# Decoder kernel: an expert stage that opens with one pair of batches, and a reordered end of self-attention

**Profile.** One profiled execution on the slowest core, in us unless ns is written; L12 is line 12 of the kernel. 1 busy time (PEld: TensorE's weight loads), 2 busy tenths in 40 slices (PEclk: granted clock), 3 DMA queues, 4 the chain that ended last, 5 costly groups with the idle time before them and its releaser, 6 DMA issues.

```text
span 1574.3 us, 31040 instructions
## 1 busy us (share of the span) xinstructions
PE 1341.1 (85%) x12432; PEld 970.2 (62%) x12432; DVE 1223.7 (78%) x2489; ACT 920.0 (58%) x1831; POOL 302.0 (19%) x261
## 2 busy tenths in 40 slices
PE   4586999999988788989966779999999797789886
PEld 2465777777766655544445567777777575445443
DVE  1887899999875766777668769999998758667775
ACT  4563677777754555654463537777777455365543
POOL 0010453232431010000001024341423210100000
PEclk9897999999999888999998869999999997899999
DMA  9910111011000000000010001110101000000001
GB/s 300 283 40 2 47 51 48 28 42 31 28 24 1 11 1 1 2 1 2 1 27 1 1 20 47 46 41 28 48 25 28 18 1 1 1 1 2 1 1 28
DMA packets 79071, 51.71 MB, mean 33 GB/s; under 512 B 5969, under 2 KB 76522, under 8 KB 78673
## 3 DMA queue, kind: packets, MB, share of 16 engines
q1 hardware_dynamic: 74832, 41.62, 8.9%
q0 software_dynamic: 4096, 8.11, 1.8%
HBM read 19.00 MB, written 31.00 MB: 32 GB/s over the span
## 4 chain that ended last, share of the span: by engine, by line
PE 68%; DVE 23%; ACT 5%; issue 3%; SPq 1%; DMA 1%; DVEq 0%; ACTq 0%
PE PS L1192 8%; PE PS L887 8%; DVE arena L2108 5%; DVE xs L2268 5%; PE PS L1234 4%; PE PS L846 3%; PE PS L830 3%; PE PS L874 3%; PE PS L895 2%; PE PS L665 2%; PE PS L926 2%; PE PS L505 2%; PE PS L903 2%; DVE xs L1751 2%; PE PS L856 2%
## 5 line engine op out<-in xcount | busy, mean ns | idle before, releaser
L1672 ACT ACTIVATE arena<-PS 128x512 f32<-128x512 f32 x256 | 138.4, 593 | 147.3 <-PE PS L1192 147.3
L2268 DVE TENSOR_REDUCE xs<-PS 128x4 f32<-128x1024 f32 x128 | 156.1, 1224 | 63.8 <-PE PS L1181 63.8
L1192 PE MATMUL PS<-arena 32*128 32x256 f32 x1024 | 144.4, 400 | 27.4 <-DVE xs L2268 25.6
L1181 PE MATMUL PS<-arena 32*128 32x256 f32 x1024 | 141.1, 412 | 7.9 <-DVE xs L2268 5.7
L1192 PEld LDWEIGHTS PS<-arena 32*128 32x128 f32 x1024 | 91.8, 185 | 87.5 <-issue 82.7
L2436 POOL TENSOR_SCALAR arena<-arena 128x512 f32<-128x512 f32 x56 | 83.2, 1486 | 323.3 <-ACT arena L1506 323.3
L887 PE MATMUL PS<-arena 128*128 128x128 f32 (+1 forms) x1024 | 127.9, 278 | 12.8 <-DVE arena L2108 12.8
L887 PEld LDWEIGHTS PS<-arena 128*128 128x128 f32 x1024 | 119.1, 191 | 25.1 <-DVE arena L2108 24.8
L2108 DVE TENSOR_TENSOR arena<-PS,consts 128x1024 f32<-128x1024 f32 x64 | 78.4, 1225 | 42.7 <-PE PS L874 42.7
L1510 ACT ACTIVATE arena<-arena 128x512 f32<-128x512 f32 x64 | 40.4, 631 | 111.6 <-POOL arena L2436 89.9
L1181 PEld LDWEIGHTS PS<-arena 32*128 32x128 f32 x1024 | 85.1, 189 | 13.0 <-issue 9.8
(11 more groups left out here) (269 smaller groups left out, 3482.3 us busy)
## 6 DMA issues: line engine op xcount, KB each, us to landing
sent<-zero SPq DMA_DIRECT2D x8, 1024.0 KB, 10.3
made<-zero SPq DMA_DIRECT2D x8, 1024.0 KB, 10.1
made<-arena SPq DMA_DIRECT2D x60, 128.0 KB, 1.8
arena<-sent SPq DMA_DIRECT2D x52, 128.0 KB, 2.1
weights<-w_pack SPq DMA_DIRECT2D x1, 3592.0 KB, 11.6
x_in<-x SPq DMA_DIRECT2D x8, 256.0 KB, 6.1
out<-xs SPq DMA_DIRECT2D x8, 256.0 KB, 2.4
consts<-const_pack SPq DMA_DIRECT2D x1, 1125.0 KB, 13.2
```

The costliest lines, as they stand in the source:

```text
L1181: mm = pe.matmul(max_banks(2 * m + part)[:, h % 2, t * T:(t + 1) * T], lhsT=m_Q[j][lanes, q, at:at + P], rhs=m_K[j][lanes, q, b * T:(b + 1 ...
L1192: mm = pe.matmul(PS[:, h, k * T:(k + 1) * T], lhsT=m_K[j][lanes, q, at:at + P], rhs=m_Q[j][lanes, q, b * T:(b + 1) * T], start=True, stop= ...
L1672: act.activation(m_P[i % 2][:, 4 * (g % 2) + h].rearrange("p k t -> p (k t)"), PS[:, h, :], ACT.Exp, scale=float(SD) ** -0.5).then_inc(*S[ ...
L2268: v.tensor_reduce(mx.rearrange("p t h -> p h t"), max_banks(s).rearrange("p h (t k) -> p h t k", k=T), AX.X, ALU.max, negate=True).then_in ...
```

**Old kernel.**

| | before |
|---|---|
| median of 3 runs | 1576.78 us (1576.04 to 1577.72) |
| profiled execution | 1576.08 us |
| its span | 1574.3 us |
| TensorE matmuls (PE) busy | 1341.1 us, 85% |
| VectorE (DVE) busy | 1223.7 us, 78% |
| ScalarE (ACT) busy | 920.0 us, 58% |
| GpSimd (POOL) busy | 302.0 us, 19% |
| mean granted TensorE clock | 0.939 of full speed |
| chain that ended last | PE 68%, DVE 23%, ACT 5%, issue 3% |

**Task.**

```python
x = _layernorm(x + _L0_attn_ref(x, ...))            # linear attention
x = _layernorm(x + _L0_xattn_ref(x, ctx_768, ...))  # cross attention
x = _layernorm(x + _L0_ffn_ref(x, ...))             # experts with gated slot attention
x = _layernorm(x + _L1_attn_ref(x, ...))            # self-attention
x = _layernorm(x + _L1_xattn_ref(x, ctx_768, ...))  # cross attention
x = _layernorm(x + _L1_ffn_ref(x, ...))             # 16 heads plus top-2 experts

def forward(hidden_states, norm_w, Wg, Wq, Wk, Wv, Wf, gnorm_w, Wo):   # _L0_ffn_ref, E=8, TOPK=2, CAP=128
    x = rms_norm(hidden_states, norm_w)
    scores = jax.nn.softmax(jnp.einsum('bsd,ed->bse', x, Wg), axis=-1)
    rw, sel = jax.lax.top_k(scores, TOPK)
    rw = rw / jnp.sum(rw, axis=-1, keepdims=True)
    ...
    xe = x_sorted[trunc.reshape(-1)].reshape(b * E, CAP, d) * mask[..., None]
    ...
    q, k, v, f = projections of xe, k, v and f with weights of each expert
    g = jax.nn.log_sigmoid(f) / GATE_NORM
    slot = 1.0 - jnp.exp(g)
    o = gsa_chunk(tr(q), tr(k), tr(v), tr(slot), tr(g)).transpose(0, 1, 3, 2, 4)
    ...
    out = (restored * rw[..., None, None]).sum(2).reshape(b, s, HIDDEN)
    return jnp.einsum('bsd,od->bso', rms_norm(out, gnorm_w), Wo)
```

**Modification.** In the expert stage, VectorE works out ranks and slots of item 0 and places only units 0 and 1 before the half steps. The turns, logits, ranks, slots and row numbers of items 1 to 3 and the shares of the gates move into half steps 0 to 3, and `rows_of_tokens` becomes `rows_in_order` (one call for item 0, one for items 1 to 3) and `weights_in_order`. The first mean squares and inverse roots cover items 0 and 1 instead of 0 to 2 (`parts`). ScalarE, not VectorE, scales the tokens of items 1 to 3. The sums and variances of item 2 move from the end of the first cross attention into the expert stage, and the normalising of items 2 and 3 from the end of linear attention into the cross attention. At the end of self-attention the turns and projections of the context are interleaved with its outputs, and the second cross attention starts on two items before it finishes the last item of self-attention. The diff, without the declarations of how often a semaphore rises:

```diff
@@ -319,7 +319,7 @@
         Z1 = [PS[:, n, :] for n in (3, 7, 1, 3)]
         Z2 = [PS[:, n, :] for n in (2, 6, 2, 5)]
         batches = ((0, 1), (1, ITEMS))
-        parts = ((0, ITEMS - 1), (ITEMS - 1, ITEMS))
+        parts = ((0, 2), (2, ITEMS))
 
 
         al = Arena(items)
@@ -689,15 +689,14 @@
 
                 turn_in(0)
                 turn_in(1)
-                if not c:
-                    context(now, 0, ITEMS - 1)
+                context(now, c, ITEMS - 1)
                 query(0)
-                turn_in(2)
                 query(1)
                 scores(0, 0)
+                scores(1, 0)
+                turn_in(2)
                 turn_in(3)
                 query(2)
-                scores(1, 0)
                 query(3)
                 scores(2, 0)
                 scores(3, 0)
@@ -724,16 +723,10 @@
 
             def experts(now):
                 turn_tokens(now, 0)
+                logits(now, 0)
+                count(now, 0)
                 turn_tokens(now, 1)
-                logits(now, 0)
-                turn_tokens(now, 2)
-                logits(now, 1)
-                count(now, 0)
-                turn_tokens(now, 3)
-                logits(now, 2)
                 gather(now, 0)
-                logits(now, 3)
-                gather(now, 1)
                 for h in range(UNITS + 3):
                     half_step(now, h)
                 sum_squares(now, 2)
@@ -938,6 +931,10 @@
             def half_step(now, h):
                 if live(h):
                     gates(now, h)
+                if h == 1:
+                    turn_tokens(now, 3)
+                    logits(now, 2)
+                    logits(now, 3)
                 if live(h - 3):
                     outputs(now, h - 3)
                 if h == UNITS + 1:
@@ -960,11 +957,14 @@
                 if live(h):
                     queries_keys(now, h)
                 if h == 0:
-                    count(now, 1)
+                    gather(now, 1)
+                    logits(now, 1)
                 if live(h - 2):
                     turn_shares(now, h - 2)
                 if live(h - 1):
                     first_scores(now, h - 1)
+                if h == 1:
+                    count(now, 1)
                 if h == UNITS:
                     sum_squares(now, 0)
                 if h == UNITS + 1:
@@ -975,6 +975,8 @@
                     slot_scores(now, h - 1)
                 if live(h):
                     decay_sums(now, h)
+                if h == 0:
+                    turn_tokens(now, 2)
 
             def self_attention(now):
                 for it in items:
@@ -1045,10 +1047,12 @@
                 outputs(1)
                 turn(3)
                 outputs(2)
+                turn_context(now, 0)
+                turn_context(now, 1)
                 outputs(3)
-                for it in items:
-                    turn_context(now, it)
-                for it in items:
+                turn_context(now, 2)
+                turn_context(now, 3)
+                for it in range(ITEMS - 1):
                     context(now, 1, it)
 
             def turn_in(now, it):
@@ -1363,12 +1367,6 @@
                 act.activation(x_kv[it], Y(it)[:, c * P:c * P + 3 * D], ACT.Copy).then_inc(*S["x_v"].up(now))
 
             def cross_attention(now, s, c):
-                if c:
-                    made_again(now, 1, 0)
-                    keep_context(now, 1, 2)
-                    rstd_of(now, 3, ITEMS - 1)
-                    made_again(now, 1, 1)
-                    keep_context(now, 1, 3)
 
                 def keep_in(it):
                     act.wait_ge(*S["xT_made"].at(now, s * ITEMS + it + 1))
@@ -1400,11 +1398,13 @@
 
                 keep_in(0)
                 keep_in(1)
-                if not c:
-                    keep_context(now, 0, ITEMS - 1)
+                keep_context(now, c, ITEMS - 1)
                 keep_query(0)
+                if c:
+                    rstd_of(now, 3, ITEMS - 1)
+                    made_again(now, 1, 1)
+                keep_query(1)
                 keep_in(2)
-                keep_query(1)
                 keep_in(3)
                 keep_query(2)
                 keep_query(3)
@@ -1428,7 +1428,7 @@
                 keep_turned(3, 1)
                 invert(2)
                 invert(3)
-                for it in range(ITEMS if c else ITEMS - 1):
+                for it in range(ITEMS if c else 2):
                     rstd_of(now, s, it)
 
             def made_again(now, n, k):
@@ -1463,17 +1463,16 @@
 
             def experts(now):
                 made_again(now, 0, 0)
-                rstd_of(now, 1, ITEMS - 1)
+                keep_turned_tokens(now, 0)
+                rstd_of(now, 1, 2)
+                rstd_of(now, 1, 3)
+                gate_exp(now, 0, 0, *batches[0])
                 made_again(now, 0, 1)
-                keep_turned_tokens(now, 0)
+                scale_tokens(now, 1)
                 keep_turned_tokens(now, 1)
-                keep_turned_tokens(now, 2)
-                gate_exp(now, 0, 0, *batches[0])
-                keep_turned_tokens(now, 3)
-                for j in sides:
-                    act.wait_ge(*S["g_xe"].at(now, j + 1))
-                    keep_tokens(now, j)
-                gate_exp(now, 0, 1, *batches[1])
+                scale_tokens(now, 2)
+                keep_first_tokens(now, 0)
+                scale_tokens(now, 3)
                 for h in range(UNITS + 3):
                     half_step(now, h)
                 rstd_of(now, 2, 0)
@@ -1483,6 +1482,18 @@
                 rstd_of(now, 2, 2)
                 rstd_of(now, 2, 3)
 
+            def scale_tokens(now, it):
+
+                act.wait_ge(*S["x_made"].at(now, ITEMS + it + 1))
+                for t in tiles:
+                    e = act.activation(g_xn[it][:, t], xs[:, it, t], ACT.Identity, scale=again[:, it, t:t + 1], bias=0.0)
+                e.then_inc(*S["g_xn"].up(now))
+
+            def keep_first_tokens(now, u):
+
+                act.wait_ge(*S["g_xe"].at(now, u + 1))
+                keep_tokens(now, u)
+
             def keep_tokens(now, u):
 
                 j = u % 2
@@ -1552,8 +1563,12 @@
             def half_step(now, h):
                 if live(h - 1):
                     decays(now, h - 1)
+                if h == 1:
+                    keep_turned_tokens(now, 2)
                 if live(h):
                     exp_f(now, h)
+                if h == 1:
+                    keep_turned_tokens(now, 3)
                 if live(h - 3):
                     keep_outputs(now, h - 3)
                 if live(h - 2):
@@ -1568,12 +1583,16 @@
                     output_squares(now, h - UNITS)
                 if live(h):
                     ln_f(now, h)
+                if h == 1:
+                    gate_exp(now, 0, 1, *batches[1])
                 if live(h - 2):
                     keep_shares(now, h - 2)
                 if h - 3 in (LAST - 4, LAST - 3):
                     keep_scatter(now, (h - 3) % 2)
                 if live(h):
                     exp_qk(now, h)
+                    if h == 0:
+                        keep_first_tokens(now, 1)
                     ln_qk(now, h)
                     gate_values(now, h)
                     sigmoid(now, h)
@@ -1620,16 +1639,22 @@
                 keep_turned(1)
                 exponentials(3)
                 keep_turned(2)
+                rstd_of(now, 3, 0)
                 keep_turned(3)
-                for it in items:
-                    act.wait_ge(*S["cT_made"].at(now, it + 1))
-                    act.activation(x_cT[it], Y(it)[0:CC, 0:P], ACT.Identity, scale=ccols[:, 0:1], bias=ccols[:, 1:2]
-                                   ).then_inc(*S["cT_kept"].up(now))
-                rstd_of(now, 3, 0)
-                keep_context(now, 1, 0)
+                keep_context_in(now, 0)
+                keep_context_in(now, 1)
                 rstd_of(now, 3, 1)
-                keep_context(now, 1, 1)
+                keep_context_in(now, 2)
+                keep_context_in(now, 3)
                 rstd_of(now, 3, 2)
+                made_again(now, 1, 0)
+                for it in range(ITEMS - 1):
+                    keep_context(now, 1, it)
+
+            def keep_context_in(now, it):
+                act.wait_ge(*S["cT_made"].at(now, it + 1))
+                act.activation(x_cT[it], Y(it)[0:CC, 0:P], ACT.Identity, scale=ccols[:, 0:1], bias=ccols[:, 1:2]
+                               ).then_inc(*S["cT_kept"].up(now))
 
             def keep_in(now, it):
                 act.wait_ge(*S["xT_made"].at(now, 5 * ITEMS + it + 1))
@@ -1856,8 +1881,6 @@
                 normalise_item(now, 0, 0)
                 normalise_item(now, 0, 1)
                 add_up_and_variance(now, 0, 3)
-                normalise_item(now, 0, 2)
-                normalise_item(now, 0, 3)
 
             def masked(now, b, it):
 
@@ -1866,18 +1889,13 @@
```

(114 more changed lines are left out.)

**Outcome.** Change in run time: -1.8%.

The changed kernel takes 1548.71 us (median of 4 runs, 1547.59 to 1550.07) against 1576.91 us for the kernel before (median of 4 runs, 1576.04 to 1577.72): a ratio of 0.982, 95% interval 0.9808 to 0.9833, or 28.2 us less, where 14 were forecast. The profiled execution took 1550.07 us.

What follows compares the result with a forecast made beforehand. TensorE and VectorE were taken as nearly full in the expert half steps, both mostly waiting in the opening. Opening 4, second entry 2.5 and first entry 0.5 us make 7 per round, 14 in two: 1562.8 us, range 1554 to 1571.

Steps and rivals of the forecast that it cites:

- the opening: Ahead of the expert half steps: first masking 8 us earlier, 4 us charged as given back, net 4 us per round.
- the entry to the second cross attention: End of self-attention: VectorE idles 2.94 us, TensorE 4.50 us before the first turn; gain 2.5 us per round, deferred work remaining.
- First ranks and first gates: Expert opening: ranks about 5 us earlier; first gather unqueued, about 4 more, so the gates start near 912 instead of 921.22.
- First masking: Round two, expert stage: near 931.5 instead of 939.35, 8 us earlier; returning TensorE work fills a 5.05 us hole.
- Given back in the half steps: Row numbers, some 3 us, and about 2 us of shares and weights before the maskings of steps 1 to 3; charged 4 us.
- Entry to the first cross attention: Start of the first cross attention: a gain of 0.5 us per round.
- The rival forecast: Masking only 3 us earlier, moved rank work costs 6 us, entries gain nothing: 3 us lost per round, 1583 us; slower 0.06.

**Why the forecast had the sign right and the size wrong.**

The change made the kernel 28.2 us faster (1576.91 to 1548.71 us); the forecast was 14, with a range that ended 5 us above the result. The main cause of the gain is the opening of the expert stage. In the two traces the opening, from the last division of the first cross attention to the third masking (VectorE multiplying the scores of a unit by the causal mask), is 8.2 and 8.4 us shorter in the two rounds; that is 16.6 of the 26.0 us between the profiled spans. With the end of self-attention and the second cross attention put back as before, the opening is 8.4 us shorter in both rounds, and the kernel took 1563.29 us, 13.6 less than before.

The forecast had 4 us per round for the opening and 2.5 us for the entry to the second cross attention. The stretches with these two gained 8.6 and 4.0 us more than that over both rounds; together this is about the size of the miss, 12.0 us between the spans. What remains nearly cancels.

Step by step, for round two, measured from the last division of the first cross attention:

- First ranks and first gates. The forecast had the ranks of item 0 about 5 us earlier, since they no longer wait for two more items, and the gates, the first matmuls of the first half step, about 9 us. Measured: ranks 12.7 to 6.6 us after the division, 6.1 earlier; gates 24.3 to 14.8 us, 9.4 earlier. Right.
- First masking, forecast 8 us earlier. This step failed: the turns, logits and the gather that move behind the gates were charged too much time on TensorE. Measured: 42.4 to 30.4 us, 12.0 earlier. The forecast left 19.5 us from the gates to the masking; it took 15.5 us. One gather, three logits and two turns took 9.4 us ahead of the old gates, where the granted clock was 0.50; behind the new gates they took 5.6 us, as TensorE was at full clock from about 903 to 910 us. They also fill more idle time than the 5.05 us that the forecast named: between gates and masking TensorE waited 2.09 and 5.05 us before, 0.53 us now. In the old opening the granted clock was 0.50 up to the gates and 0.78 behind them; in the new one it was 0.50 while VectorE ranked item 0, then 0.76. That the clock can weigh this much was shown in the old kernel: with 17 matmuls that nobody reads in the waits of TensorE, one execution kept the clock at 1.00 and reached the first masking 36.0 us after the division instead of 42.4. It did so with the old order, so at least 36.0 - 30.4 = 5.6 us of the 12.0 are the new order itself. How the other 6.4 split between order and clock is not settled.
- Given back in the half steps, where row numbers and shares now stand ahead of the maskings: forecast 4 us. Measured: from the first to the third masking 22.0 us instead of 18.4, 3.6 given back. VectorE spends 1.8 us on row numbers and 2.2 us on shares and weights right ahead of the second and third masking, and TensorE waits 1.22 and 1.89 us for them, 0.15 and 0.18 before. Right.
- Entry to the second cross attention: forecast 2.5 us. Measured 4.8 and 4.2 us in the traces, over stretches that also hold most of the expert stage. The wait that it named was the right one and the size was wrong: VectorE's wait of 2.94 us for the inverse root of item 2, and shorter ones, are gone, and the same work takes 11.8 instead of 16.0 us in round one and 11.8 instead of 16.9 in round two. The forecast took something off for work deferred; VectorE did that work before as well. Its idle time in the 16.0 us fell from 4.2 to 1.0 us, and most of the other 1.0 us is in three small operations that took 1.98 us and now take 1.14. It is mostly not TensorE's clock: with that held up by unread matmuls in the old order, VectorE still took 15.8 us in both rounds. With this part of the change alone the kernel took 1570.36 us, 6.5 less.
- Entry to the first cross attention: forecast a gain of 0.5 us. With its order put back in the changed kernel the time was 1549.09 against 1548.71 us, no difference that stands out of the runs.
- What the forecast did not have at all: stretches whose instructions stay the same change length. The heads got 2.8 and 1.1 us shorter with the whole change, 1.4 and 3.0 us longer without its part at the second cross attention, and 0.1 us shorter and 2.8 us longer with that part alone. This is why 13.6 and 6.5 us from the two parts do not add up to 28.2. The granted clock goes with it: over the first 50 us of the heads in round two it was 0.86 in the four traces in which they are as long as before or 1.1 us shorter, and 0.80 in the four in which they are 2.8 to 3.1 us longer. What makes the clock fall at other places in unchanged code is not shown by a run of its own.

The rival forecast, 1583 us, rested on a first masking only 3 us earlier and 6 us given back; it was 12.0 earlier and 3.6 given back.

**What to carry to other kernels.**

Where a stretch between two full pipelines is a chain of small steps on several engines, ask for the least data that lets the next stage begin, and push the rest in behind it: here 12.0 us came earlier at the first masking and 3.6 us went back. When a wait of the engine that limits a stretch disappears, take nothing off for work that is only moved on the same engine: here VectorE's idle time fell by 3.2 us and the stretch by 4.2. Forecast such a change with a price for matmuls at both clock levels, and with a few us of allowance for unchanged stretches.

**What the runs showed of the hardware.**

Unchanged code is not unchanged time. The heads of round two went from -1.1 to +3.1 us in seven altered kernels, none of which changed them, and the granted clock over their first 50 us was 0.86 or 0.80 with it. Linear and first cross attention of round two were 2.5 to 2.6 us longer in the three kernels with the new opening, but 2.5 us longer too where only unread matmuls ahead of the second cross attention were added to the kernel before, and 0.1 us with the second entry alone. And a clock kept up by unread matmuls is not to be relied on: 10 runs of one kernel spread from 1569.8 to 1578.95 us, where 14 of the kernel before spread from 1575.48 to 1578.51. The Trainium skill, page "TensorE: Matmul & The Clock Gate", section "What's actually happening", says that the number of matmuls that run at the lower clock at a kernel's start differs from run to run of the same kernel. The mean granted clock of these 10 runs differs too, from 0.945 in the slowest to 0.950 in the fastest; where in the kernel they differ, no trace here shows.
